# A fused cross-attention and mixture-of-experts block: reordering the hand-over from the last attention unit to the expert jobs

**Profile.** The page is one execution under the profiler, slowest core; times in us unless marked ns, Lnnn a source line. Parts: engine busy times, 40 slices in busy tenths (PEclk is TensorE's granted clock), DMA queues, the critical chain, the costliest instruction groups (busy, mean ns, idle before and its releaser), DMA issues.

```text
span 419.3 us, 5894 instructions; the slowest of 8 cores (413.4 to 419.3 us)
## 1 busy us (share of the span) xinstructions
PE 382.8 (91%) x2016; PEld 175.4 (42%) x2016; DVE 280.9 (67%) x701; ACT 195.2 (47%) x271; POOL 280.8 (67%) x142
## 2 busy tenths in 40 slices
PE   0578879999999999999999999999999979889997
PEld 0354433333334333443442333223233223579996
DVE  6789777877686968386868786774874837523322
ACT  4262333345533543465326343533634576597541
POOL 9174237987999797758777977997799898110000
PEclk9988589999999999999999999999999999999999
DMA  6768900514400360304004506403201010000000
GB/s 154 226 184 201 232 39 2 155 75 116 151 2 1 78 191 0 78 0 152 0 1 91 180 2 175 150 3 114 87 2 50 2 50 2 0 2 2 14 2 13
DMA packets 13525, 31.17 MB, mean 74 GB/s; under 512 B 2052, under 2 KB 3342, under 8 KB 13496
## 3 DMA queue, kind: packets, MB, share of 16 engines
q1 hardware_dynamic: 13496, 30.80, 26.2%
HBM read 22.72 MB, written 0.33 MB: 55 GB/s over the span
## 4 chain that ended last, share of the span: by engine, by line
PE 70%; DVE 11%; ACT 4%; DMA 4%; issue 4%; POOL 4%; SPq 2%; DVEq 0%; POOLq 0%; ACTq 0%
PE op L833 20%; PE pa L784 10%; PE st L808 9%; PE st L813 9%; PE pa L923 6%; PE mp L734 3%; DMA stage<-in_wq 3%; POOL esum L466 2%; PE mp L736 2%; PE mp L849 2%; PE mp L735 2%; DVE junk L1094 2%; DVE pm L1097 2%; PE mp L860 2%; DVE st L1119 2%
## 5 line engine op out<-in xcount | busy, mean ns | idle before, releaser
L466 POOL TENSOR_TENSOR esum<-esum,E 128x1024 f32<-128x1024 f32 (+1 forms) x83 | 195.4, 2354 | 22.8 <-ACT E L595 15.4
L595 ACT ACTIVATE E<-st 128x1024 f32<-128x1024 f32 (+1 forms) x104 | 106.3, 1024 | 161.7 <-PE st L813 92.0
L833 PE MATMUL op<-E,V 128*64 128x512 f32 (+1 forms) x416 | 111.7, 620 | 0.0
L1097 DVE TENSOR_REDUCE pm<-pa 128x1 f32<-128x481 f32 x112 | 70.3, 652 | 17.8 <-PE pa L784 17.6
L808 PE MATMUL st<-Q,K 66*128 66x512 f16 (+1 forms) x208 | 77.3, 382 | 3.2 <-ACT E L595 1.9
L813 PE MATMUL st<-Q,K 128*128 128x512 f16 (+1 forms) x208 | 78.2, 382 | 0.0
L784 PE MATMUL pa<-K,Q 65*128 65x320 f16 x224 | 75.6, 338 | 0.6 <-issue 0.2
L1094 DVE CUSTOM_DVE_ANT_0 junk<-pa,WB 128x320 f32<-128x320 f32 x112 | 54.2, 490 | 19.2 <-PE pa L784 13.8
L1119 DVE SCALAR_TENSOR_TENSOR st<-WB,anyb,st 128x512 f32<-128x512 f32 (+1 forms) x48 | 48.0, 1017 | 16.5 <-PE st L808 15.6
L784 PEld LDWEIGHTS pa<-K,Q 65*128 65x128 f16 x224 | 21.7, 97 | 67.7 <-DVE pm L1094 37.3
L808 PEld LDWEIGHTS st<-Q,K 66*128 66x128 f16 (+1 forms) x208 | 20.6, 99 | 41.8 <-ACT E L595 21.9
(11 more groups left out here) (158 smaller groups left out, 474.4 us busy)
## 6 DMA issues: line engine op xcount, KB each, us to landing
WB<-bias_rel SPq DMA_DIRECT2D x8, 1536.0 KB, 8.0
K<-arena SPq DMA_DIRECT2D x23, 200.1 KB, 3.9
Q<-arena SPq DMA_DIRECT2D x23, 128.0 KB, 2.4
stage<-in_w SPq DMA_DIRECT2D x4, 512.0 KB, 3.7
arena<-in_w SPq DMA_DIRECT2D x4, 512.0 KB, 6.4
arena<-in_ctxT SPq DMA_DIRECT2D x2, 512.0 KB, 10.2
arena<-in_rope_k SPq DMA_DIRECT2D x2, 512.0 KB, 12.7
stage<-in_wq SPq DMA_DIRECT2D x2, 512.0 KB, 9.7
```

Of the source, the lines that this page charges most:

```text
L466: pool.tensor_tensor(acc[0:r], acc[0:r], E[0:r, n % ERING, :], ALU.add).then_inc(s["sum_up"], 1)
L595: act.activation(E[0:r, n % ERING, :], stp[n % 2][0:r, :], ACT.Exp).then_inc(s["e_up"], 1)
L833: last = pe.matmul(op[hf * D:hf * D + D, :], V[0:r, b, t, g * D:(g + 1) * D], E[0:r, n % ERING, hf * 512:hf * 512 + 512], start=(t == 0), ...
L1097: dve.tensor_reduce(pm[:, hq, c:c + 1], src, AX.X, ALU.max).then_inc(s["pa_max"], 1)
```

**Starting point.**

- time, median of 3 runs: 420.41 us (419.59 to 451.07)
- the profiled execution: time, span of its slowest core: 421.13 us, 419.3 us
- spans of the cores: 413.4 to 419.3 us
- busy share of the span: PE, DVE, ACT, POOL: 91%, 67%, 47%, 67%
- chain that ended last: PE 70%, DVE 11%, ACT 4%, DMA 4%, issue 4%, POOL 4%
- last score matmuls end, first `up` starts (slowest core): about 354 us, 355.98 us
- denominators inverted on ACT: Ln, Exp (128x512 each): 0.60 us, 0.63 us
- sixteenth `down` ends, span ends: about 416.4 us, 419.3 us

**Computes.**

```python
def attn(q, kv, mask):                      # per batch; H=16, HKV=4, D=64
    Q, K, V = heads(q @ Wq), heads(kv @ Wk), heads(kv @ Wv)
    Q, K = rope(Q), rope(K)
    scores = einsum('bhqd,bhkd->bhqk', Q, repeat(K, 4)) * D ** -0.5 + rel_pos_bias[:, rel]
    attn = softmax(where(mask, scores, -1e9))
    return einsum('bhqk,bhkd->bhqd', attn, repeat(V, 4)).reshape(B, M, H * D) @ Wo

def ffn(xt):                                # 8 experts, hidden 512, top 2
    probs = softmax(xt @ gate_w.T)
    top_w, top_i = top_k(probs, 2)
    top_w = top_w / (top_w.sum(-1, keepdims=True) + 1e-09)
    h = gelu(einsum('td,ndh->tnh', xt, w1) + b1, approximate=False)
    out_all = einsum('tnh,nhd->tnd', h, w2) + b2
    return (take(out_all, top_i) * top_w[:, :, None]).sum(1)

x = x + tanh(g_xattn) * attn(layernorm(x), ctx, mask)
x = x + tanh(g_ffn) * ffn(layernorm(x))
```

**Modification.** ScalarE loads the table that holds gelu as soon as its last attention exponential is issued, and runs `gelu(0)` ahead of copying the last unit's output out of PSUM. The last unit's denominators are no longer inverted on ScalarE: its copy of the output now scales by 1/SUM_UNIT, and VectorE takes a `reciprocal` of the denominators in PSUM (128x512). TensorE runs `up(1)` before the denominators and puts `out_proj` of the last unit after `up(2)`, `down(0)` and `up(3)`; the first batch's gate weights are turned two jobs later than before. The second batch's norm, turn, gate logits and gate run one to two jobs later on every engine. One part of the first batch's gate moves from step 11 of the last unit to behind the unit. The high parts of the last two weight chunks are made one job later, and on GpSimd one of the two low parts moves ahead of the last `normalise`.

```diff
-GATE_STEPS = {9: (0, 1), 10: (2,), 11: (3,)}
-GATE_REST = (4,)
+GATE_STEPS = {9: (0, 1), 10: (2,)}
+GATE_REST = (3, 4)
+GATE_JOBS = {5: (0, 1), 6: (2, 3), 7: (4,)}
-W_JOBS = {0: 6, 1: 7}
+W_JOBS = {1: 6, 2: 7}
...
+            chunk_low(W_JOBS[1])
             normalise(UNITS - 1)
-            for n in range(NJOBS):
-                if n in W_JOBS:
-                    chunk_low(W_JOBS[n])
+            chunk_low(W_JOBS[2])
...
-                act.activation(oraw[:, :], op[:, :], ACT.Copy).then_inc(s["o_sb"], 1)
+                scale = 1.0 if u < UNITS - 1 else 1.0 / SUM_UNIT
+                act.activation(oraw[:, :], op[:, :], ACT.Copy, scale=scale).then_inc(s["o_sb"], 1)
...
-            attention_out(UNITS - 1)
-            denominator(UNITS - 1)
+            act.preload_act_table_set("gelu_and_others")
             for n in range(NJOBS):
                 gelu(n)
+                if n == 0:
+                    attention_out(UNITS - 1)
                 if n in W_JOBS:
                     chunk_high(W_JOBS[n])
 
-                if n == 1:
+                if n == 3:
                     act.preload_act_table_set("natural_log_exp_and_others")
                     rstd_of(QT, TT, 3)
-                if n == 3:
+                if n == 4:
                     tokens_out(1)
-                if n == 5:
+                if n == 6:
                     gate_exp(1)
...
             up(0)
             times_v(UNITS - 1, KT - 1)
+            up(1)
             denominator(UNITS - 1)
-            up(1)
-            turn_weights(0)
-            out_proj(UNITS - 1)
             for n in range(NJOBS):
                 if n + 2 < NJOBS:
                     up(n + 2)
+                if n == 1:
+                    out_proj(UNITS - 1)
                 down(n)
 
                 if n == 1:
+                    turn_weights(0)
+                if n == 2:
                     turn_tokens(1)
-                if n == 2:
+                if n == 3:
                     gate_logits(1)
...
+            def last_denominator():
+
+                dve.wait_ge(s["den_ps"], UNITS)
+                dve.wait_ge(s["on_up"], UNITS - 1)
+                dve.reciprocal(rden[:, :], mp[:, :]).then_inc(s["rden_up"], 2)
...
-            weights_out(0)
-            residual(last_u)
-            dve.wait_ge(s["y_up"], UNITS)
-            token_variance(QT, TT, TT + QT, 3)
+            last_denominator()
             for n in range(NJOBS):
-                if n == 0:
-                    token_norm(QT, TT, 3)
                 accumulate(n)
                 if n + 1 in B2_AFTER:
                     add_biases(B2_AFTER.index(n + 1))
                 if n == 0:
+                    residual(last_u)
+                    dve.wait_ge(s["y_up"], UNITS)
+                    token_variance(QT, TT, TT + QT, 3)
+                if n == 1:
+                    token_norm(QT, TT, 3)
+                    weights_out(0)
+                if n == 2:
                     turned_low(M, 2 * M, 3)
-                if n == 1:
+                if n == 3:
                     gate_start(1)
-                if 3 <= n < NE:
-                    gate_weights(1, n - 3)
+                for part in GATE_JOBS.get(n, ()):
+                    gate_weights(1, part)
```

**After the run.** Change in run time: -0.87%.

The changed kernel takes 416.94 us (median of 10 runs) against 420.42 us (10 runs) for the kernel before: a ratio of 0.9913 with a 95% interval of 0.9888 to 0.9938, so 0.9% less, inside the range of 415.8 to 419.4 us. Of the ten runs two of the kernel before and one of the changed kernel were slow (451 to 465 us); they are in the medians, and the ratio leaves them out.

What follows compares the result with a forecast made beforehand. The prediction took TensorE to set the end from the first expert layer on: 3.48 us of its idle time, less 0.5 us for the reciprocal, gives 3.0 us, so 420.4 falls to 417.4 us, between 415.8 and 419.4 us.

Steps and rivals of the forecast that it cites:

- four waits: TensorE idle before denominators (0.79 us), output projection (1.15), second batch's token turn (0.51) and an up layer (1.03): 3.48 us.
- The half microsecond: Allowance taken off the gain for VectorE's unpriced 128x512 reciprocal delaying the output projection: 0.5 us.
- The bound on the reciprocal: Before the output projection: a VectorE reciprocal up to 3.1 us costs nothing; one of 4.3 us brings back about 1.2.
- The first wait: TensorE's 0.79 us before the denominators, for VectorE's last sum; claimed gone because up(1), needing no sum, stands there.
- The third wait: TensorE's 0.51 us before the second batch's tokens are turned; claimed gone since the norm has over a job of slack.
- The fourth wait: TensorE's 1.03 us before an up layer, for gelu behind table loads; claimed gone as gelu's table loads early.
- The strongest way to the other side: Reciprocal, with GpSimd's chunk ahead of the product, delays projection, norm and table loads some 5 us or more: 422 us.

**Why the prediction was right, and which of its steps were not.**

**The main cause.** The gain is TensorE idle time between the last attention matmuls and the steady expert jobs. In the same 20 us window the slowest core's TensorE idled for 3.48 us before and for 0.44 us after, and from the first expert matmul to the end every one of the eight cores needs 3.3 to 3.6 us less (63.1 to 63.4 us before, 59.8 us after); the measured times are 420.42 and 416.94 us. The prediction took TensorE to set the end from the first expert layer on. Before the change that held only behind some 373 us; until then ScalarE set the pace: inverse, table loads and gelus followed one another from 361.24 us until the third gelu at 372.27 us, and TensorE waited wherever it came too soon. What removes the idle time is the new order of the work. The last projection stands behind two more up layers and one down layer, which cover the inverse of the denominators and the product, and the second batch's norm, turn and gate, with two of ScalarE's table loads, stand one to two jobs later, behind that late projection. With the projection alone put back the kernel took 422.8 us, with the second batch's gate alone put back (on VectorE in part) 420.88 us. Either one of the two, undone, uses up the whole gain. Undone one at a time, the early table load with gelu ahead of the copy is worth half a microsecond and the inverse on VectorE 0.2 to 0.3 us. No run undid these two together, and none undid the moves of up(1), of the weight chunks or of the first batch's gate alone, so their shares are not shown.

**The size of the gain: right, in part by choice of the value.** The prediction added four waits of TensorE, 3.48 us, took off 0.5 us for the reciprocal and came to 3.0 us, 417.4 us. In idle time as the profile shows it, 3.48 - 0.44 = 3.04 us came back. The half microsecond was chosen between 0 and 1.2 us for an instruction that no row priced; that it came close is luck in part. The stretch shrank by nearly 0.5 us more, since a wait costs more than its bracket: matmuls are shown until later than the next one could start. Behind the start of a down layer's 16 matmuls, for example, the next matmul starts 1.79 us later when nothing holds it; before the second batch's tokens were turned it took 2.46 us (371.82 - 369.36), so that this wait cost 0.67 us and not 0.51 us. Counted so, from start to start, the four waits on core 7 cost 0.86, 1.32, 0.67 and 1.22 us, 4.07 us in all, and the one that is left costs 0.60 us: 3.47 us, against the 3.49 us by which the stretch shrank.

**The bound on the reciprocal: right but for the hand-overs.** The prediction said that an inverse of up to 3.1 us would be free, and one of 4.3 us would bring back 1.2 us. It measured 3.36 us and brought back a wait of 0.44 us, where the bound gives some 0.26 us. The matmuls in between covered 4.51 us (362.75 to 367.26 us); reciprocal and product took 4.63 us, and the three hand-overs from engine to engine, which the sum had at nothing, 0.32 us. With a copy of the same shape (0.69 us) in place of the reciprocal the wait was gone and the stretch was 59.1 us instead of 59.8 us. The Trainium skill ("VectorE: DVE Perf Modes", section "First, the fixed hardware budget") says that VectorE's reciprocal is an iterated divide with a repeat count of 8; the trace agrees in so far as it is far longer than a copy of the same shape, and what it measured is 4.9 times as long (3.36 against 0.69 us).

**The first wait "goes" because up(1) needs no sum: the wait went, but this step was not needed for it.** The wait of 0.79 us before the denominators was for VectorE's last sum. In the kernel before, five small instructions of the first batch's gate stand between VectorE's last two sums, and the last one ends 3.14 us behind the first up matmul (359.12 - 355.98). In the changed kernel that part of the gate stands behind the sums, and the last one ends 2.08 us behind the first up matmul (359.05 - 356.97), 2.1 to 2.3 us on the eight cores. Before, then after:

```profile
355.72 1.22 DVE L1234 TENSOR_TENSOR esum<-esum,E 128x1024 f32<-128x1024 f32 x1
...
357.90 1.22 DVE L1234 TENSOR_TENSOR esum<-esum,E 65x1024 f32<-65x1024 f32 x1
```

```profile
355.58 3.47 DVE L1238 TENSOR_TENSOR esum<-esum,E 128x1024 f32<-128x1024 f32 x2
```

TensorE's last attention matmuls keep it until 2.43 us behind the first up matmul (359.40 us, where up(1) starts), so by these rows the sum would be there in time without up(1). What up(1) does is to make the denominators start 1.4 us later (360.81 instead of 359.40 us). Since a wait of 0.44 us is left for what hangs on them, up(1) behind the denominators may well be the better order here; that is an estimate from these rows, and no run tried it. As a term of its own the step is shown wrong: with only up(1) moved ahead of the denominators in the kernel before, that wait was gone, but the denominators started 0.55 us later, ScalarE's chain of inverse, table loads and gelus with them, the waits up to the projection grew from 1.15 to 2.41 us, and the stretch grew by 0.5 to 0.8 us.

**The third wait goes because the norm has more than a job of slack: gone, with less slack than that.** The second batch's normed tokens are ready at 371.77 us and TensorE turns them at 373.77 us, 2.0 us later, where a job takes TensorE 3.1 to 3.3 us. With the inverse on ScalarE again a wait of 0.63 us stood at this place.

**The fourth wait goes because the gelu table is loaded early: wrong cause.** With the early load and gelu ahead of the copy taken out again no up layer waited for gelu; the stretch was 60.3 to 60.4 us instead of 59.8 us. The half microsecond came another way: the late ScalarE gave GpSimd its weight chunk late, and that chunk, ahead of the product in GpSimd's order, delayed the product by 0.6 us. The fourth wait (1.03 us, for gelu behind two table loads) needs those loads to stand two jobs later, now that the projection is late: with the second batch's gate put back, ScalarE stood still for 6.01 us until the variance was there, and an up layer waited for gelu again, 0.47 us, the tokens' turn 1.32 us and, on four cores, the gate logits 1.10 us.

**The strongest way to the other side did not happen, but its mechanism is real.** The prediction named a reciprocal with GpSimd's chunk ahead of the product. In the changed kernel the chunk was over at 364.25 us, two microseconds before the reciprocal ended. In the kernel without the early load the chunk did hold the product, and the wait before the projection was 0.98 us instead of 0.44 us; in the one with a copy for the reciprocal it held the product too, but TensorE was not yet there. And had the projection not been moved, the reciprocal would have made the kernel slower than before: 4.95 us of waiting, and a time of 422.8 us.

**What was not needed.** With the rest of the change in place, moving the inverse from ScalarE to VectorE did next to nothing: with Ln and Exp on ScalarE, in the new order, the kernel took 416.27 us and the stretch was 60.0 to 60.1 us. Two more table loads of 1.28 us were hidden but for a wait of 0.63 us, about what the long reciprocal costs.

**What to carry to other kernels.**

Add up the waits of the engine that bounds the kernel in the stretch that the change touches: counted from start to start, that sum (4.07 us here) is the most that a reordering can give, and here 3.5 us of it came back. But price a reordering as a whole. Look first for the chain that the waits hang on: before, it was ScalarE's, and up(1) moved alone into one wait made that chain start later and lost some 0.6 us. A late projection without a late gate gained nothing. A slow instruction (3.36 us against 1.23 us) is harmless when the bounding engine has other work in front of its result, so look for that work before looking for a faster instruction.

**What the runs showed of the hardware.**

TensorE's clock took a second toll behind long waits. In the kernel with the projection put back, 4.95 us of idle time were followed on core 6 by a granted clock of 0.50 (1.2 GHz) in the window from 365 to 370 us, up matmuls started 0.21 us apart instead of 0.11 us, and about 2.8 us were lost beside the wait. The Trainium skill ("TensorE: Matmul & The Clock Gate", section "What's actually happening") says that the clock halves when TensorE has idled and returns with activity; this trace agrees.

With up(1) moved ahead of the denominators in the kernel before, the waits of 0.70 and 1.71 us were followed by a lower clock on four of the eight cores (3, 4, 6 and 7) and not on the others. Here are core 7 and core 0, in windows that begin 9.1 to 9.2 us behind the first up matmul (after the stretch and its length: busy us of PE, PEld, DVE, ACT and POOL, granted clock, DMA share, GB/s):

```profile
365.00:370.00 5.00, 5.00 (x33) 4.31 (x32) 1.36 (x6) 4.92 (x12) 1.40 (x2) 0.66 0.01 3
```

```profile
363.00:368.00 5.00, 5.00 (x48) 4.72 (x47) 1.36 (x6) 4.92 (x12) 1.49 (x2) 1.00 0.01 3
```

All eight took 63.9 us from the first up matmul to the end all the same. On the cores with the lower clock the two later waits (0.49 and 1.03 us on core 0) are missing: ScalarE's chain of gelus and table loads set the pace there (the third gelu starts 16.87 us behind the first up matmul on core 7 and 16.84 us on core 0), and the slower matmuls only filled the time in which TensorE would have waited. With the second batch's gate put back the clock fell on four cores as well (0, 3, 4 and 6), behind a wait of 1.32 us, and there the stretch was 63.6 us, against 63.3 to 63.4 us on the other four. A lower clock costs time where TensorE sets the pace, as with the projection put back, and little or none where it would have waited.
